# Attention on one core: V's row laid out as one column of ones and three parts of 32 columns

## The edit

V's row had three parts of 33 columns, 32 values and one extra column each: ones behind the first part, zeros behind the other two (99 columns). Now it has one column of ones in front and three parts of 32 columns behind it (97). L832 moves 97 columns per product instead of 99, L833 65 instead of 66. One memset of zeros goes away; the denominator is read from column 0, the values from columns 1 to 96.

```diff
-HV = HD + 1
-VP = 3 * HV
+VP = 1 + 3 * HD
+VL = 1 + 2 * HD
...
-        v_out = sb("a_v_out", [P, H, NS, 3, HV], BF16)
+        v_out = sb("a_v_out", [P, H, NS, VP], BF16)
...
-        v_part = lambda i: v_out.rearrange("p h s t v -> p (h s) t v")[:, :, i, 0:HD]
+        v_part = lambda i: v_out.rearrange("p h s v -> p (h s) v")[:, :, 1 + i * HD:1 + (i + 1) * HD]
...
-            pool.memset(v_out[:, :, :, 0, HD:HV], 1.0).then_inc(ones_ready, 1)
-            pool.memset(v_out[:, :, :, 1:3, HD:HV], 0.0).then_inc(ones_ready, 1)
+            pool.memset(v_out[:, :, :, 0:1], 1.0).then_inc(ones_ready, 1)
...
-                    act.activation(v_out[:, :, s, 0, 0:HD], values, ACT.Copy).then_inc(evacuated, 1)
+                    act.activation(v_out[:, :, s, 1:1 + HD], values, ACT.Copy).then_inc(evacuated, 1)
...
             def group_parts(g):
-                return o_bank[g % 2][:, 0:U * VP].rearrange("p (u t v) -> p u t v", u=U, t=3)
+                return o_bank[g % 2][:, 0:U * VP].rearrange("p (u v) -> p u v", u=U)
...
-                dve.reciprocal(denom[:, :, :], group_parts(g)[:, :, 0, HD:HV]).then_inc(inverted, 1)
+                dve.reciprocal(denom[:, :, :], group_parts(g)[:, :, 0:1]).then_inc(inverted, 1)
...
-                dve.tensor_tensor(scaled[:, us, :, :], group_parts(g)[:, us, :, 0:HD],
+                dve.tensor_tensor(scaled[:, us, :, :], group_parts(g)[:, us, 1:VP].rearrange("p u (t d) -> p u t d", t=3),
...
-                    last = pe.matmul(out[:, 0:2 * HV], low[par][:, c, keys], block_v[:, 0:2 * HV], start=False,
+                    last = pe.matmul(out[:, 0:VL], low[par][:, c, keys], block_v[:, 0:VL], start=False,
                                      stop=(c == NCK - 1 and k == NB - 1))
```

More of the change, by code:

```diff
@@ L419, in _ @@
                 act.activation(w_parts[name][:, 0, :, :], w_f32[name][:, :, :], ACT.Copy).then_inc(w_top_ready, 1)
-            act.wait_ge(ones_ready, 2)
+            act.wait_ge(ones_ready, 1)
             act.wait_ge(ada_ready, 2 * KD)
@@ L446, in _ @@
                         act.wait_ge(v_split, (n + 1) * 3)
-                        act.dma_start(v_tiles[n], v_out.rearrange("p h s t v -> p (h s t v)")).then_inc(v_stored, 16)
+                        act.dma_start(v_tiles[n], v_out.rearrange("p h s v -> p (h s v)")).then_inc(v_stored, 16)
                     k = NS + j - TURN_AT
```

## The program it belongs to

```python
x = _ln(src) * (1.0 + scale) + shift
q = (x @ Wq + bq).reshape(B, S, N_HEAD, HEAD_DIM).transpose(0, 2, 1, 3)
k = (x @ Wk + bk).reshape(B, S, N_HEAD, HEAD_DIM).transpose(0, 2, 1, 3)
v = (x @ Wv + bv).reshape(B, S, N_HEAD, HEAD_DIM).transpose(0, 2, 1, 3)
scores = jnp.einsum('bhqd,bhkd->bhqk', q / math.sqrt(HEAD_DIM), k)
scores = scores + attention_bias
scores = jnp.where(src_mask, -jnp.inf, scores.astype(jnp.float32))
probs = jax.nn.softmax(scores, axis=-1).astype(v.dtype)
ctx = jnp.einsum('bhqk,bhkd->bhqd', probs, v)
...
```

## The kernel as it stood

| | before |
|---|---|
| median of 3 runs | 4352.74 us |
| profiled execution, its own time | 4355.78 us |
| its span in the trace | 4354.0 us |
| PE busy in the span | 4111.3 us (94%) |
| DVE / ACT / POOL busy | 2813.8 / 2842.6 / 2891.6 us |
| stretch 430 to 2760 us (attention): PE / ACT / POOL / DVE busy of 2330 | 2328.4 / 2139.8 / 2121.1 / 1900.9 us |
| granted TensorE clock in that stretch | 1.00 |

### Profiler output for the unedited kernel

The page is one execution under the profiler, slowest core; times in us unless marked ns, Lnnn a source line. Parts: engine busy times, 40 slices in busy tenths (PEclk is TensorE's granted clock), DMA queues, the critical chain, the costliest instruction groups (busy, mean ns, idle before and its releaser), DMA issues. The chain is left out here.

```text
span 4354.0 us, 99578 instructions
## 1 busy us (share of the span) xinstructions
PE 4111.3 (94%) x35921; PEld 3458.4 (79%) x35921; DVE 2813.8 (65%) x7615; ACT 2842.6 (65%) x4057; POOL 2891.6 (66%) x2578
## 2 busy tenths in 40 slices
PE   7896999999999999999999999789999998699997
PEld 6674888888888888888888888667777776467676
DVE  5563888888888888888888888533223322766664
ACT  4443999999999999999999999543333332333432
POOL 5663999999999999999999999542322232434342
PEclk9997999999999999999999999899999998799999
DMA  6769878787888798887878787511111212101000
GB/s 216 239 225 307 274 256 273 261 274 260 269 267 268 267 310 273 259 273 259 274 258 274 258 269 265 191 20 43 45 41 45 46 50 88 39 23 46 30 30 20
DMA packets 272429, 803.63 MB, mean 185 GB/s; under 512 B 86656, under 2 KB 136336, under 8 KB 196624
## 3 DMA queue, kind: packets, MB, share of 16 engines
q1 hardware_dynamic: 270864, 784.94, 55.7%
q10 hardware_dynamic: 1152, 12.98, 0.7%
HBM read 703.07 MB, written 94.77 MB: 183 GB/s over the span
## 5 line engine op out<-in xcount | busy, mean ns | idle before, releaser
L674 POOL TENSOR_TENSOR b_low<-b_probs 128x512 f16<-128x512 f32 x1536 | 1578.1, 1042 | 213.7 <-ACT b_probs L766 159.4
L685 DVE CUSTOM_DVE_ANT_0 b_scores<-b_s_bank,b_scores 128x512 f32<-128x512 f32 x2048 | 1409.3, 688 | 466.3 <-PE b_s_bank L852 392.5
L766 ACT ACTIVATE b_probs<-b_t_bank 128x512 f32<-128x512 f32 x2048 | 1214.0, 593 | 206.9 <-PE b_t_bank L846 154.8
L759 ACT ACTIVATE b_scores<-b_scores,b_shift 128x1024 f32<-128x1024 f32 x1024 | 1169.2, 1142 | 20.6 <-DVE b_lifted L690 20.6
L846 PE MATMUL b_t_bank<-ident,b_scores 128*128 128x128 f32 x6144 | 1002.2, 272 | 0.0
L844 PE MATMUL b_s_bank<-b_kst,b_qst 128*128 128x512 f32 x2046 | 990.6, 484 | 11.2 <-DMA b_mask_add<-mask_add 6.1
L846 PEld LDWEIGHTS b_t_bank<-ident,b_scores 128*128 128x128 f32 x6144 | 794.6, 140 | 143.5 <-issue 0.2
L832 PE MATMUL b_o_bank<-b_vh,b_probs 128*128 128x99 bf16 x8192 | 890.6, 208 | 6.5 <-POOL b_low L674 6.5
L833 PE MATMUL b_o_bank<-b_vh,b_low 128*128 128x66 bf16 x8192 | 862.5, 193 | 0.0
L832 PEld LDWEIGHTS b_o_bank<-b_vh,b_probs 128*128 128x128 bf16 x8192 | 711.6, 97 | 7.2 <-POOL b_low L674 7.2
L833 PEld LDWEIGHTS b_o_bank<-b_vh,b_low 128*128 128x128 f16 x8192 | 664.8, 98 | 23.2
(11 more groups left out here) (225 smaller groups left out, 5762.1 us busy)
## 6 DMA issues: line engine op xcount, KB each, us to landing
b_scores<-in_fside SPq DMA_DIRECT2D x512, 1024.0 KB, 6.1
b_qst<-q SPq DMA_DIRECT2D x128, 256.0 KB, 6.5
b_kst<-k SPq DMA_DIRECT2D x128, 256.0 KB, 7.8
q<-a_parts SPq DMA_DIRECT2D x32, 512.0 KB, 5.1
k<-a_parts SPq DMA_DIRECT2D x32, 512.0 KB, 9.9
v<-a_v_out ACTq DMA_DIRECT2D x8, 1584.0 KB, 5.2
b_vh<-v SPq DMA_DIRECT2D x32, 396.0 KB, 6.9
a_x_in<-in_x SPq DMA_DIRECT2D x8, 1024.0 KB, 6.1
```

The costliest lines, as they stand in the source:

```text
L674: pool.tensor_tensor(low[t % 2][:, c, :], probs[t % 2][:, c, :], top[t % 2][:, c, :], ALU.subtract).then_inc(pool_low, 1)
L685: dve.tensor_tensor_reduce(scores[w][:, cols], s_bank[c % SB][:, :], scores[w][:, cols], -1.0, 3.0e38, ALU.add, ALU.min, chunk_min[w % 2][ ...
L759: act.activation(scores[w][:, cols], scores[w][:, cols], ACT.Exp, bias=shift[w][:, 0:1], scale=-1.0).then_inc(exp_done, 1)
L766: act.activation(probs[w % 2][:, c, :], t_bank[c][:, :], ACT.Copy).then_inc(copied, 1)
```

## Timing with the edit

About level: a run takes 0.25% less time than it did.

The changed kernel takes 4342.07 us (median of 12 runs, 4339.78 to 4345.63), against 4353.28 us for the kernel before in the same session: ratio 0.9975, 95% interval 0.9966 to 0.9983, so 11 us or 0.25% faster. The forecast was 4346 us, with a chance of 0.28 for a gain above 0.2%.

A forecast was written before the change was run, and what follows sets the result against it. TensorE was taken to bound the attention stage. Three columns fewer per pair gave 8.4 us over three steps in four, or 5.6 us if only two columns count; 7 us was taken: 4346 us, range 4341 to 4353.

The forecast's parts named there:

- TensorE sets the pace: Attention stage: TensorE runs 867 steps in 1000 us, 1.153 us each, with hardly any recorded idle time.
- A product is paid by its columns: Products with V: about 0.45 ns a column, so 1.36 ns off every pair and 5.5 ns off a step.
- Three steps in four are paid: Attention stage: VectorE holds one step of a tile's four, so 1536 steps gain 5.5 ns each, 8.4 us.
- The size: Whole kernel: a gain of 7 us was taken, between 8.4 us and 5.6 us, giving 4346 us.
- That allowance: Short product with V: if not held by its columns, only 2 columns of 3 count and 5.6 us remain.
- within 0.2%: Whole kernel: the case of a time within 0.2% of the kernel before, chance 0.67.
- The rows' distance in SBUF: Products with V: rows 97 apart might cost 2 ns each, 25 us, giving about 4369 us; slower had chance 0.05.

## Looking back

### Why the prediction was right in its mechanism and low in its size

**The cause of the gain.** The kernel became 11 us faster (4353.28 to 4342.07 us, ratio 0.9975, interval 0.9966 to 0.9983; 9.8 us when both were timed once more) because TensorE, which sets the pace of the attention stage, spends less time on the eight products with V in three of every four steps. Those three steps of a tile became 17.7 ns shorter together, and 17.6 ns of that lie between the first product with V and the mask. With the new layout but two columns of zeros at the row's end, so that the products moved 99 and 66 columns again and rows lay as far apart as before, the kernel took 4352.95 us beside 4353.61: the whole gain was gone. So nothing of it that shows comes from VectorE's reading or from where the ones stand. With the new counts and rows still 99 apart it took 4347.2 us, half of the gain; with rows 97 apart and only the results in PSUM 99 apart 4341.3 us, the changed kernel beside them 4343.05 us. In the kernel with half of the gain the products with V had 14.7 of the 17.6 ns, so the counts make most of what the products gain; but about 5 ns a tile were lost behind them, in transposes and products of Q and K. In these runs the full gain came only with the counts and the shorter rows together; the old counts on rows 97 apart were not run.

**"TensorE sets the pace": right.** In the stretch from 1000 to 2000 us it was busy for 999.4 us in both kernels, and the number of steps in it rose from 867 to 869. VectorE, ScalarE and GpSimd had the same busy time in the whole kernel within 2 us.

**"A product is paid by its columns": right in the large.** The estimate was 0.45 ns a column, from the difference between the two products' mean durations. Making the short product 32 columns wider in one free step of four made the kernel 27 us slower (4342.07 to 4369.02 us); in the trace that step's sum rose by 27.6 us, 0.42 ns a column, one cycle at the 2.4 GHz at which the stage ran (granted clock 1.00). For the columns of the change the traces have 0.38 to 0.49 ns each within the products with V. The Trainium skill, page "TensorE: Matmul & The Clock Gate", section "Back-to-back issue gap", gives an isolated matmul a gap of N / 2.4 + 2.5 ns at the full clock; by that formula four pairs of 99 and 66 columns are an estimate of 295 ns, and four of 97 and 65 one of 290 ns. For a stream of weight loads and matmuls the same section of the Trainium skill has about 81 ns per matmul at 128 columns. Here every product has its own weight load, and the traces have 301.6 and 295.8 ns for eight, 37.7 ns each at 82.5 columns on average before: that is within 7 ns a step of the formula, and the difference of 5.7 ns is near its 5. The trace goes with the formula and shows nothing of a pace like 81 ns.

**"Three steps in four are paid": right.** In one step of each tile, the held one, TensorE waits for VectorE, which must finish the score of two chunks ago before its bank can be used again. Summed over the stage, that step took 615.9 us before and 615.7 us after, while the other three fell from 1750.9 to 1740.8 us; the wait behind the first transpose grew from 82 to 88 ns. When the products of the held step were made 59 ns longer (32 columns more in each of its four short products), its sum stayed too (616.4 us), but the step two further on became 18 us longer in sum.

**The size: low, and this is the step that missed.** The trace of before gave 11 us with all steps paid and 8.4 us with three in four, and the forecast then took 7 us, to allow for a short product that would not be faster at 65 columns than at 66. That allowance is the term that was wrong; by it "within 0.2%" was called the likeliest outcome, and a gain of 0.25% came. With 66 columns in the short product and all else as changed, the paid steps took 2.6 us more, at least the price by the column, so the column counts. The 8.4 us themselves came out near: apart from the stage's first step, the paid steps became 5.9 ns shorter each where 5.5 had been worked out, 9.1 us in all. (The first step itself differs by more than 1 us from run to run.) The timed gain was 11 us, and 9.8 us the second time. The rows' distance in SBUF, looked at only as a way to lose time (2 ns a product), was on the side of the gain: with rows left 99 apart about 5 us of the 11 were missing.

**And the near hit is partly luck.** The forecast took the counts to be the whole of the gain. With rows 99 apart, 97 and 65 columns were worth 4.9 us in the paid steps (4347.3 us in time), and in the old layout 98 and 65 columns were worth 2.8 us in both, not clear of noise in time. The price by the column held within the products (0.41 and 0.38 ns), but 5.0 and 6.4 ns a tile were lost in the rest of the steps, for which the sum had no term. That the changed kernel lost nothing there (2510.7 ns before, 2510.6 after) wasn't foreseen.

**What stays open.** Why the distance matters wasn't settled. Each product reads one row of V in a partition, so the distance decides where that row starts. V's two buffers are also 64 bytes shorter each with rows of 97 columns (16 rows x 2 columns x 2 bytes), so the tiles allocated behind them, the scores and probabilities among them, lie at other addresses, and the transfers that load V are 2% smaller. And in all three kernels that lost time behind the products, the long product left columns of the row unread; with rows of 99 and all 99 read nothing was lost there. Which of these counts was not tried.

### What to carry to other kernels

Where TensorE sets the pace, a column of zeros in the moving operand is paid like any other: count how often it is moved, not how small it is (here 3 of 165 columns in 8192 pairs, 0.25% of the kernel). Before summing a gain over all steps, look at which step ends at another engine's chain and leave that one out; but don't put work there as if it were free, since what stands ahead of a mask or another releasing instruction puts off the next chain as well: 59 ns more of products in the held step cost 18 us where the same in a free step cost 27. A few columns fewer can also be given back elsewhere in the step, so time the rest of the loop and not the shortened instructions alone: with rows left 99 apart, 14.7 ns a tile were saved in the products and 5 ns lost behind them. For differences of a few nanoseconds per matmul use the distances between starts, apart by place in the tile: the means of duration were 207 ns in a kernel of 4347 us and in one of 4341 us.

### What was not expected of the hardware

- The distance between rows of the moving operand in SBUF (198 or 194 bytes), with the same 97 and 65 columns read, or the addresses that follow from it, changed the kernel by about 5 us: 4347.22 us (4345.10 to 4349.21) against 4341.34 us (4340.21 to 4342.50). More than half of it lay in instructions that don't read V (5.3 of 9.0 ns a tile). The distance between the results in PSUM changed nothing.
- The distances between starts are not even within a step: in the kernel before, the short product followed the long one after 44.2, 48.8, 43.4 and 43.6 ns in the four blocks of 128 keys, all with 99 columns; in the changed one after 43.3, 47.5, 43.1 and 44.8 ns with 97. On average the second block was the slow one in every kernel.
- A product of Q and K that has to wait for its bank also takes about 20 ns more afterwards: its start to the next transpose was 337 ns in the held step and 316 to 319 ns in free ones in the kernel before, and 336 and 316 ns in the changed one. When longer products in the held step made the step two further on wait too, its distance rose from 316 to 336 ns.
